# Other part lengths in a scatter-by-block graph layer, the limits judged inside the leftover sums, and another order in step 0

## The chip, the cores and the metric

The kernel runs on one core of a Trainium2 chip. The metric is the device time of one execution in microseconds (us). The core's engines are TensorE (PE, with its weight loads as PEld), VectorE (DVE), ScalarE (ACT) and GpSimd (POOL). SyncE (SP) issues most of the DMAs. Each engine works through its own list in order and meets the others at semaphores.

## The reference

Node features x (12500 x 64) pass one layer of edge attention over 200000 edges, which come sorted by dst, and then a residual and a layer norm:

```python
hidden_edge_emb = jnp.tanh(edge_emb @ W1 + b1) @ W2 + b2
msg = hidden_atom_emb[edge_list[:, 1]] * hidden_edge_emb
attn = jnp.exp(msg @ linear_coef)
dest = edge_list[:, 0]
num = jax.ops.segment_sum(msg * attn, dest, num_segments=n)
den = jax.ops.segment_sum(jnp.broadcast_to(attn, msg.shape), dest, num_segments=n)
return jnp.where(den > 0, num / den, num)
...
x = _layernorm(x + _L0_gnn_ref(x, edge_attr_64, ...), axis=-1)
```

`edge_list[:, 1]` is dst, so messages read x in sorted order; `edge_list[:, 0]` is src, a random node, so the sums go to random nodes.

## The kernel before

**Steps.** The edges are cut into 391 groups of 512, one per step. In step s, PE turns the edge features (`ed`), runs two layers (`h`, W2) and picks x rows through a one-hot matmul (`xg`). DVE multiplies them (`rows`) and sums the score. ACT takes exp and scales the rows (L932, `scale_rows`). PE also counts in `psRank` how many edges have gone to each block of 128 nodes, and DVE turns that into a row number per edge (`slot`, L1200). POOL then scatters the four rows of every partition to DRAM with four indirect DMAs (L649). Steps overlap: ACT finishes the rows of step s-2 in step s. There are eight buffers for rows and slots (UNROLL), so `slot` of step s waits until the scatters of step s-8 have landed.

**Parts.** The steps are grouped into six parts (STARTS). Each part has its own region in DRAM, with CAP x 128 rows for each of the 98 blocks. The middle of each block's room is cleared ahead with `zero`; FULL/2 rows at either side are not, since they are expected to be filled. `limits` holds what shows that this went well: no block over CAP x 128, no side under FULL/2. If a limit is broken, `flag_i` starts a second, general pass over all edges at the end.

**Units.** When a part is complete, its rows come back, two blocks (a unit) at a time: SP loads them (L588, `back_all`), DVE makes a pick matrix (L1245), PE adds by matmul (L827), DVE adds to `acc` (L1255). The units of part c are spread over later steps by hand: UNITS and LOOPS say how many units stand in which eight steps (an iteration) and in which half steps. SP issues a step's units in the middle of its own step, ahead of that step's loads of `ed` and `win`. The first unit of a part waits on SP for all scatters of that part and, since the buffer is shared, for all sums of the part before (`un.free`); everything that SP has to load for later steps stands behind it.

**Leftover sums.** 70 of the 98 blocks of part 4 and all of part 5 are left for the tail (`tail`, SUBS): first 20 pieces of four or three blocks of part 4 (picks L1245, sums L848, turned back L856, added L1300), then the last part (L867), and with it the finishing of the nodes (division, residual, norm, output). Between the last step and `tail`, DVE works out the limits (L1355 to L1369). PE works on at most four pieces whose picks are ready.

**Start.** DVE makes constants and the bias of the second layer (`make_bias`, L1065 to L1074), then step 0. ACT does the exp and the scaling of step 0's rows at the end of its step 1.

Of the kernel before, what the change touches and what calls it, by code (L numbers as in the profile page):

```python
# [14 lines left out]
P = 128  # L15
# [6 lines left out]
BIG = float(1 << 19)  # L22
UNROLL = 8
RING = 4
STARTS = (0, 100, 204, 284, 340, 375)
PARTS = len(STARTS)
CAP = (5, 5, 4, 3, 2, 1)
FULL = (384, 384, 288, 160, 96, 0)
RINGS = (6, 6, 8, 8, 12)
PICKS = (3, 3, 4, 5, 8)  # L30
UNITS = {13: ((0, 3, 8, 16),), 14: ((0, 6, 0, 16),), 21: ((0, 4, 0, 11),), 26: ((1, 3, 8, 16),), 27: ((1, 6, 0, 16),), 34: ((1, 4, 0, 11),),
         36: ((2, 4, 8, 16),), 37: ((2, 7, 0, 16),), 41: ((2, 7, 0, 16),), 42: ((2, 7, 0, 16),),
         43: ((3, 6, 8, 16),), 44: ((3, 12, 0, 16),), 45: ((3, 12, 0, 16),), 46: ((3, 12, 0, 16),), 47: ((3, 7, 0, 9),),
         48: ((4, 14, 0, 14),)}
AT_END = 35
LOOPS = {3: (9, None, 0, ((1, 10),)), 15: (6, 0, 6, ((2, 15),)), 28: (6, 1, 6, ((3, 14),)), 38: (3, 2, 8, ((4, 28), (5, 28)))}
LOOP_AT = (9, 9, 11, 0, 0)


@dataclass  # L40
# [13 lines left out]
def node_sums_kernel(nc, x, src, dst, edge, W1, b1, W2, b2, coef, out):  # L54
# [51 lines left out]
    with ExitStack() as ctx:  # L106
# [247 lines left out]
        def real(s):  # L354
            return not isinstance(s, int) or 0 <= s < NG
# [543 lines left out]
        def _(act):  # L899
# [35 lines left out]
            def step(s, u, i, middle):  # L935
                h = u % 2

                def keep_x():
                    act.wait_ge(x_made, s)
                    late(act, msg_ready, s - 2)  # L940
                    nc.scalar.copy(xg[:, 1 - h, :, :], psX[:, 0:J * D]).then_inc(x_ready, 1)  # L941

                if isinstance(s, int) and s == 1:
                    act.wait_ge(weights_in, 16 * 3)
                    keep_x()
                if real(s):
                    act.wait_ge(edT_made, s + 1)
                    late(act, h1_made, s - 1)
                    nc.scalar.copy(edT[:, h, :], psT[:, 0:2 * P]).then_inc(edT_ready, 1)  # L949
                if real(s - 1) and not (isinstance(s, int) and s == 1):  # L950
                    keep_x()
                if isinstance(s, int) and s == 0:
                    act.wait_ge(weights_in, 16 * 3)
                if isinstance(s, int) and s == 15:
                    act.wait_ge(low_ready, GT + 1)
                v = (u - 2) % UNROLL
                last = real(s - 2) and not (isinstance(s, int) and s == 2)
                if last:
                    attention(s - 2, v, h)
                if real(s):  # L960
                    act.wait_ge(h1_made, s + 1)
                    late(act, h2_made, s - 1)
                    nc.scalar.activation(h1[:, h, :], psH1[:, 0:2 * P], ACT.Tanh, bias=b1c[:, 0:1]).then_inc(h1_ready, 1)  # L963
                if last:
                    scale_rows(s - 2, v)
                if isinstance(s, int) and s == 0:
                    src_turned_back(0, SOON, P - SOON)
                    act.wait_ge(minus_ready, 1)
                    make_rel(0)
                if isinstance(s, int) and s == 1:  # L970
                    act.wait_ge(low_ready, 1)
                    attention(0, 0, 0)
                    scale_rows(0, 0)
# [81 lines left out]
        def _(dve):  # L1055
# [44 lines left out]
            nc.vector.tensor_scalar(drop_own[:, :], ident[:, :], -BIG, None, ALU.mult).then_inc(consts, 1)  # L1100
            nc.vector.tensor_copy(iota_p, iota_n[:, :]).then_inc(iota_kept, 1)
            nc.vector.memset(dst4[:, GT - 1, :], 0).then_inc(rest_padded, 1)
            make_bias()

            def split_src(k):

# [61 lines left out]
            def step(s, u, i, middle):  # L1168
# [3 lines left out]
                if isinstance(s, int) and s == 0:  # L1172
                    make_hot(0, 0)
                    dve.wait_ge(first_dst_in, 16)
                    nc.vector.tensor_scalar(first_base[:, :], first_dst[:, 0:2 * GE:GE], float(LAST_WINDOW), None, ALU.min).then_inc(first_based, 1)
                    dve.wait_ge(first_based, 1)
                    first_onehot(0)
                    dve.wait_ge(dst_in, 16)
                    bases(0, 1)
                    split_first(0, 0, 0, 2)  # L1180
                    split_second(0, 0, 2)
# [88 lines left out]
            def flush():  # L1270
                keep(waiting.pop(0))

            def tail():

                events = {}
                for a in range(len(SUBS)):
                    events.setdefault(a + 3 if a < LATE - 1 else a + 2, []).append((add_sums, a))
                for f, (b, n, a) in enumerate(FINISH):
                    k = a + 2
                    events.setdefault(k, []).append((finish_first, f))  # L1280
                    events.setdefault(min(k + 1, LATE + 17), []).append((finish_second, f))
                    events.setdefault(min(k + 3, LATE + 18), []).append((finish_third, f))
                for k in range(max(events) + 1):
                    if k < len(SUBS):
                        dve.wait_ge(back1_in[k % TR], (k // TR + 1) * 16)
# [65 lines left out]
                    i.then_inc(y_ready, 1)  # L1351

            run_steps(dve, step, put, flush, waiting)
            dve.wait_ge(part_counted, PARTS)
            link(nc.vector.tensor_tensor(both[0:1, :, :], counts[0:1, :, 0, :], counts[0:1, :, 1, :], ALU.add))  # L1355
            link(nc.vector.tensor_reduce(limits[0:1, 0:PARTS], both[0:1, :, :], AX.X, ALU.max))
            dve.wait_ge(viol_made, 1)
            nc.vector.tensor_reduce(limits[0:1, 2 * PARTS + 1:2 * PARTS + 2], early[0:1, :, :].rearrange("p d b -> p (d b)"), AX.X, ALU.max)
            nc.vector.tensor_tensor(both[0:1, :, :], counts[0:1, :, 0, :], counts[0:1, :, 1, :], ALU.min)
            nc.vector.tensor_reduce(limits[0:1, 2 * PARTS:2 * PARTS + 1], psRank[0:1, 0:2], AX.X, ALU.max)  # L1360
            dve.drain()
            link(nc.vector.tensor_reduce(limits[0:1, PARTS:2 * PARTS], both[0:1, :, 0:NB - 1], AX.X, ALU.min))
            nc.vector.tensor_scalar(limits[0:1, 2 * PARTS + 1:2 * PARTS + 2], limits[0:1, 2 * PARTS + 1:2 * PARTS + 2], float(FULL[0] // 2), None, ALU.is_gt)
            for c in range(PARTS):
                nc.vector.tensor_scalar(limits[0:1, c:c + 1], limits[0:1, c:c + 1], float(CAP[c] * P), None, ALU.is_gt)
                m = nc.vector.tensor_scalar(limits[0:1, PARTS + c:PARTS + c + 1], limits[0:1, PARTS + c:PARTS + c + 1], float(FULL[c] // 2), None, ALU.is_lt)
            link(m)
            link(nc.vector.tensor_reduce(limits[0:1, 0:1], limits[0:1, :], AX.X, ALU.max))
            nc.vector.tensor_scalar(flag_i[0:1, 0:1], limits[0:1, 0:1], 0.0, None, ALU.is_gt).then_inc(flag_ready, 1)  # L1369
            dve.wait_ge(sum_kept, TAIL)  # L1370
            dve.wait_ge(xres_in, 16 * (NF + 1))
            tail()
# [61 lines left out]
```

## Time and profile before

| | |
|---|---|
| median of 3 runs | 2110.33 us (2104.79 to 2113.41) |
| the profiled execution | 2104.5 us, of which 2102.6 us are its span |
| busy in the span | PE 83%, POOL 74%, DVE 69%, ACT 45% |
| mean granted TensorE clock | 0.867 of full speed |

Busy shares are means over the span. What bounds the kernel is read from who waits for whom in each stage: the start, the 391 steps, and the tail after them.

### The profile page before, as it was taken

The numbers are of one execution on the slowest core, as the hardware profiler recorded it, in microseconds if no ns is written. First come the engines' busy times: TensorE is split into PE (matmuls) and PEld (weight loads), VectorE is DVE, ScalarE is ACT, GpSimd is POOL, SyncE is SP. The second block draws the span as 40 slices with busy tenths as digits, with TensorE's granted clock in tenths as the row PEclk, the third lists the DMA queues.
The fourth block names the chain that finished last, engine by engine and source line by source line (L and its number), as shares of the span: only waits on it lengthen the run. The fifth ranks groups of instructions, "written<-read, shape, count | busy, mean of one in ns | idle before, by whom it ended". The sixth has DMA issues, their size and how long they took to land.

```text
span 2102.6 us, 52057 instructions
## 1 busy us (share of the span) xinstructions
PE 1741.0 (83%) x15750; PEld 1455.1 (69%) x15750; DVE 1448.9 (69%) x3417; ACT 953.6 (45%) x3763; POOL 1559.7 (74%) x1601
## 2 busy tenths in 40 slices
PE   7867777767889997977779898897889998999794
PEld 5645555545678886855567787785778886888694
DVE  7855555555668776755567787776778786877777
ACT  5644444444444443544444443445444454444335
POOL 5777777777777777777777777777777777777745
PEclk9987777888898999988798998988899898999795
DMA  6633333446455556433344655643567754544452
GB/s 188 174 99 96 108 101 98 109 106 155 135 149 151 153 146 175 115 84 89 81 132 128 168 162 136 181 111 85 151 166 184 188 140 126 154 134 118 122 127 67
DMA packets 318060, 278.01 MB, mean 132 GB/s; under 512 B 134700, under 2 KB 260863, under 8 KB 317899
## 3 DMA queue, kind: packets, MB, share of 16 engines
q1 hardware_dynamic: 251203, 213.18, 39.7%
q0 software_dynamic: 50048, 52.95, 7.8%
q10 hardware_dynamic: 16648, 9.92, 1.8%
q8 instruction: 78, 1.28, 0.3%
q14 instruction: 83, 0.68, 0.1%
HBM read 186.66 MB, written 89.21 MB: 131 GB/s over the span
## 4 chain that ended last, share of the span: by engine, by line
POOL 45%; PE 23%; issue 17%; DMA 6%; DVE 4%; ACT 2%; SPq 2%; POOLq 0%; DVEq 0%; ACTq 0%
POOL scattered_rows L649 45%; PE bank L827 7%; DMA scattered_rows<-rows,slot 5%; PE bank L761 4%; PE bank L778 3%; PE bank L771 2%; PE bank L848 2%; PE bank L752 1%; PE bank L759 1%; ACT rows L932 1%; PE bank L724 1%; PE bank L744 1%; DMA win<-in_x 1%; PE bank L726 1%; ACT sq L1001 1%
## 5 line engine op out<-in xcount | busy, mean ns | idle before, releaser
L649 POOL DMA_INDIRECT scattered_rows<-rows,slot x1564 | 1516.7, 970 | 494.4 <-issue 465.0
L1200 DVE TENSOR_REDUCE slot<-bank 128x4 uint32<-128x396 f32 x391 | 221.0, 565 | 456.7 <-DMA scattered_rows<-rows,slot 414.0
L827 PEld LDWEIGHTS bank<-back_all,index_f 128*128 128x128 f32 x3444 | 438.4, 202 | 20.4 <-issue 9.7
L827 PE MATMUL bank<-back_all,index_f 128*128 128x65 f32 x3444 | 434.4, 282 | 6.4 <-DVE acc L1255 6.2
L932 ACT ACTIVATE rows<-rows 128x64 f32<-128x64 f32 x1564 | 411.6, 337 | 0.1
L941 ACT COPY xg<-bank 128x256 f32<-128x256 f32 x391 | 145.6, 372 | 545.1 <-PE bank L771 519.9
L724 PE MATMUL bank<-hot,drop_own 128*128 128x396 bf16 x391 | 144.7, 370 | 270.4 <-DVE slot L1200 269.2
L949 ACT COPY edT<-bank 128x256 f32<-128x256 f32 x391 | 143.3, 367 | 483.8 <-PE bank L752 482.3
L761 PE MATMUL bank<-W2d,h 128*128 128x128 f32 x1564 | 320.0, 334 | 0.0
L778 PE MATMUL bank<-edT,W1d 128*128 128x256 f32 x782 | 298.0, 466 | 2.6 <-ACT edT L949 2.6
L724 PEld LDWEIGHTS bank<-hot,drop_own 128*128 128x128 bf16 x391 | 46.4, 119 | 340.6 <-DVE slot L1200 335.5
L761 PEld LDWEIGHTS bank<-W2d,h 128*128 128x128 f32 x1564 | 236.6, 217 | 55.8 <-issue 17.3
L1245 DVE TENSOR_TENSOR index_f<-bank,back_all 128x1280 f32<-128x1280 f32 (+3 forms) x210 | 261.1, 1244 | 0.4 <-issue 0.4
L1134 DVE TENSOR_TENSOR hot<-bank,block_b 128x396 bf16<-128x396 f32 x391 | 218.8, 560 | 0.0
L1157 DVE TENSOR_TENSOR rows<-bank,xg 128x256 f32<-128x256 f32 x391 | 163.5, 418 | 79.7 <-ACT xg L941 78.5
L771 PE MATMUL bank<-win,onehot 128*128 128x64 bf16 x1564 | 212.6, 206 | 0.0
L771 PE MATMUL bank<-rest,onehot 128*128 128x64 bf16 x1564 | 211.8, 207 | 0.0
L771 PE MATMUL bank<-win_low,onehot 128*128 128x64 bf16 x1564 | 211.0, 205 | 0.0
L963 ACT ACTIVATE h<-bank,b1c 128x256 f32<-128x256 f32 x391 | 184.9, 473 | 29.0 <-PE bank L778 28.3
L752 PE MATMUL bank<-ident,ed 128*128 128x128 f32 x782 | 176.1, 311 | 3.4 <-DMA ed<-in_edge_attr 3.4
L771 PEld LDWEIGHTS bank<-win,onehot 128*128 128x128 bf16 x1564 | 176.9, 119 | 0.0
L771 PEld LDWEIGHTS bank<-rest,onehot 128*128 128x128 bf16 x1564 | 172.1, 120 | 5.3
(146 smaller groups left out, 2874.3 us busy)
## 6 DMA issues: line engine op xcount, KB each, us to landing
ed<-in_edge_attr SPq DMA_DIRECT2D x390, 128.0 KB
rel_all<-relative_dst SPq DMA_DIRECT2D x194, 256.0 KB
back_all<-scattered_rows SPq DMA_DIRECT2D x98, 330.0 KB
scattered_rows<-rows,slot POOLq DMA_INDIRECT x1564
back_all<-scattered_rows SPq DMA_DIRECT2D x49, 264.0 KB
win<-in_x SPq DMA_DIRECT2D x391, 32.0 KB
back_all<-scattered_rows SPq DMA_DIRECT2D x49, 198.0 KB
scattered_rows<-zero ACTq DMA_DIRECT2D x14, 462.0 KB
```

The costliest lines, as they stand in the source:

```text
L649: nc.gpsimd.indirect_dma_start(out=rows_dram[:, :], out_offset=bass.IndirectOffsetOnAxis(ap=slot[:, v, j:j + 1], axis=0), in_=rows[:, v, j ...
L724: pe.matmul(psRank[:, 0:J * NBK], drop_own[:, :], o, start=False, stop=False, skip_group_check=True)
L752: m = pe.transpose(psT[:, a * P:a * P + P], ed[:, r, a * P:a * P + P], ident[:, :])
L761: m = pe.matmul(o[:, a * P:a * P + P], h1[:, h1_, a * P:a * P + P], W2d[:, :], start=False, stop=(a == 1))
L771: m = pe.matmul(psX[:, j * D:j * D + D], onehot[:, h1_, j:GE:J], pieces[k], start=(k == 0), stop=(k == 2))
L778: pe.matmul(psH1[:, 0:2 * P], W1d[:, :], edT[:, h, :], start=True, stop=True).then_inc(h1_made, 1)
L827: m = pe.matmul(psSums[un.half][:, b * ACC:(b + 1) * ACC], pick0[un.c][:, un.pick, b * CAP[un.c] + k, :], back0[un.c][:, un.v, b, k, 0:ACC ...
L932: m = nc.scalar.mul(rows[:, v, j, 0:D], rows[:, v, j, 0:D], rows[:, v, j, ATT:ATT + 1])
L963: nc.scalar.activation(h1[:, h, :], psH1[:, 0:2 * P], ACT.Tanh, bias=b1c[:, 0:1]).then_inc(h1_ready, 1)
L1134: nc.vector.tensor_tensor(hot[:, u % 2, :, :], iota_j, block_b[:, bass.ds(s * J, J)].rearrange("p (j a) -> p j a", a=1).to_broadcast([P, J ...
L1200: nc.vector.tensor_reduce(slot[:, u, :], psRank[:, 0:J * NBK].rearrange("p (j b) -> p j b", j=J), AX.X, ALU.max).then_inc(slot_ready, 1)
L1245: return nc.vector.tensor_tensor(to, iota_p.rearrange("p (a n) -> p a n", a=1).to_broadcast(shape), low.to_broadcast(shape), ALU.is_equal)
```

## The change

1. Parts of 98, 98, 82, 58, 38 and 17 steps take the place of 100, 104, 80, 56, 35 and 16. FULL and the tables of units and loops follow.
2. The limits are worked out by two functions that are called from `tail` at pieces 6 and 10.
3. In step 0, `make_bias` stands behind the first one-hot. In ACT's step 1, the exp and scaling of step 0's rows stand ahead of the tanh of step 1.

```diff
-STARTS = (0, 100, 204, 284, 340, 375)
+STARTS = (0, 98, 196, 278, 336, 374)
...
-FULL = (384, 384, 288, 160, 96, 0)
+FULL = (352, 352, 288, 192, 96, 0)
...
-         43: ((3, 6, 8, 16),), 44: ((3, 12, 0, 16),), 45: ((3, 12, 0, 16),), 46: ((3, 12, 0, 16),), 47: ((3, 7, 0, 9),),
-         48: ((4, 14, 0, 14),)}
+         43: ((3, 11, 0, 16),), 44: ((3, 11, 0, 16),), 45: ((3, 11, 0, 16),), 46: ((3, 11, 0, 16),), 47: ((3, 5, 0, 7), (4, 3, 12, 16)),
+         48: ((4, 11, 0, 14),)}
...
+                if isinstance(s, int) and s == 1:
+                    act.wait_ge(low_ready, 1)
+                    attention(0, 0, 0)
+                    scale_rows(0, 0)
                 if last:
                     attention(s - 2, v, h)
...
             nc.vector.memset(dst4[:, GT - 1, :], 0).then_inc(rest_padded, 1)
-            make_bias()
...
                     first_onehot(0)
+                    make_bias()
...
+            def find_limits(f):
+                dve.wait_ge(part_counted, PARTS)
...
+            def judge_limits(f):
...
             def tail():

-                events = {}
+                events = {6: [(find_limits, 0)], 10: [(judge_limits, 0)]}
```

The bodies of `find_limits` and `judge_limits` are the lines L1354 to L1369 of before, cut in two after L1362.

**DVE behind the last step.** Before (`acc` is the last sum of the steps, `index_f` the picks of the first pieces):

```order
L1255 TENSOR_TENSOR acc<-acc,bank 128x130 x3
L1355 TENSOR_TENSOR both<-counts 1x588
L1356 TENSOR_REDUCE limits<-both 1x6
L1358 TENSOR_REDUCE limits<-early 1x1
L1359 TENSOR_TENSOR both<-counts 1x588
L1360 TENSOR_REDUCE limits<-bank 1x1
L1362 TENSOR_REDUCE limits<-both 1x6
L1363 TENSOR_SCALAR limits<-limits 1x1
```

Now, from the pick of piece 6 on:

```order
L1245 TENSOR_TENSOR index_f<-bank,index_i 128x1024
L1275 TENSOR_TENSOR both<-counts 1x588
L1276 TENSOR_REDUCE limits<-both 1x6
L1278 TENSOR_REDUCE limits<-early 1x1
L1279 TENSOR_TENSOR both<-counts 1x588
L1280 TENSOR_REDUCE limits<-bank 1x1
L1282 TENSOR_REDUCE limits<-both 1x6
L1320 TENSOR_TENSOR acc<-acc,bank 128x195
L1245 TENSOR_TENSOR index_f<-bank,index_i 128x768
```

The first half of the limits now stands between the pick of piece 6 and the addition of piece 3, and the pick of piece 7 behind both; the second half stands in the same way behind the pick of piece 10.

**ACT in steps 1 and 2.** Before:

```order
L949 COPY edT<-bank 128x256
L963 ACTIVATE h<-bank,b1c 128x256
L926 COPY rows<-low_f 128x4
L927 ACTIVATE rows<-score 128x4
L932 ACTIVATE rows<-rows 128x64 x4
L949 COPY edT<-bank 128x256
```

Now:

```order
L949 COPY edT<-bank 128x256
L926 COPY rows<-low_f 128x4
L927 ACTIVATE rows<-score 128x4
L932 ACTIVATE rows<-rows 128x64 x4
L967 ACTIVATE h<-bank,b1c 128x256
L949 COPY edT<-bank 128x256
```

The six instructions of step 0's rows moved ahead of the tanh of step 1.

**SP at the first unit of part 4** (`back_all` of 128x2x132). Before, from step 382's loads on:

```order
L533 DMA ed<-in_edge_attr 128x256
L535 ISA
L535 DMA win<-in_x 128x64
L533 DMA ed<-in_edge_attr 128x256
L535 ISA
L535 DMA win<-in_x 128x64
L555 DMA rel_all<-relative_dst 128x1024
L588 DMA back_all<-scattered_rows 128x2x132
L529 TENSOR_LOAD base_row
```

Now, from step 380's loads on:

```order
L529 TENSOR_LOAD base_row
L529 ISA x8
L533 DMA ed<-in_edge_attr 128x256
L535 ISA
L535 DMA win<-in_x 128x64
L533 DMA ed<-in_edge_attr 128x256
L535 ISA
L535 DMA win<-in_x 128x64
L555 DMA rel_all<-relative_dst 128x1024
L588 DMA back_all<-scattered_rows 128x2x132
L533 DMA ed<-in_edge_attr 128x256
```

The wait of the first unit moved from ahead of step 384's loads to ahead of step 382's. The last unit of part 3 stands in step 379 where it stood in step 380.

## Rows read from the trace of the kernel before

**Rows 1.** The page: the span, and POOL's group (busy, mean ns, idle).

```profile
span 2102.6 us, 52057 instructions
...
L649 POOL DMA_INDIRECT scattered_rows<-rows,slot x1564 | 1516.7, 970 | 494.4 <-issue 465.0
```

**Rows 2.** Timeline of POOL: start, duration, idle before; steps 0, 1 and 390.

```profile
20.21 1.15 POOL L649 DMA_INDIRECT scattered_rows<-rows,slot  x1 [17.25 <-ACT rows L932]
...
26.02 0.97 POOL L649 DMA_INDIRECT scattered_rows<-rows,slot  x1 [0.84 <-ACT rows L932]
...
2013.09 0.97 POOL L649 DMA_INDIRECT scattered_rows<-rows,slot  x1 [0.30 <-issue]
```

**Rows 3.** Timelines of ACT and POOL: rows of step 384 made, and taken.

```profile
1965.53 1.05 ACT L932 ACTIVATE rows<-rows 128x64 f32<-128x64 f32 x4
...
1978.69 0.97 POOL L649 DMA_INDIRECT scattered_rows<-rows,slot  x1 [0.31 <-issue]
```

**Rows 4.** Timeline of the start, 11 to 21 us, all engines.

```profile
11.71 0.55 DVE L1118 TENSOR_SCALAR onehot<-back_all,first_base,part 128x512 bf16<-128x512 int32 x1
...
12.33 0.39 PE L759 MATMUL bank<-b2p,ones_b 3*128 3x256 bf16 x1
...
16.33 0.37 ACT L949 COPY edT<-bank 128x256 f32<-128x256 f32 x1 [1.35 <-PE bank L752]
...
17.49 0.47 ACT L963 ACTIVATE h<-bank,b1c 128x256 f32<-128x256 f32 x1 [0.79 <-PE bank L778]
...
18.18 1.06 ACT L932 ACTIVATE rows<-rows 128x64 f32<-128x64 f32 x4
...
19.99 0.56 DVE L1200 TENSOR_REDUCE slot<-bank 128x4 uint32<-128x396 f32 x1
```

**Rows 5.** Timeline of DVE between the last step and the picks.

```profile
1990.28 0.75 DVE L1355 TENSOR_TENSOR both<-counts 1x588 f32<-1x588 f32 x1
...
1993.81 0.14 DVE L1363 TENSOR_SCALAR limits<-limits 1x1 f32<-1x1 f32 x1
...
1995.01 4.08 DVE L1245 TENSOR_TENSOR index_f<-bank,index_i 128x1024 f32<-128x1024 f32 x4
```

**Rows 6.** Timeline of the leftover sums: picks of pieces 6 and 7, sum of 7, loads.

```profile
2005.40 1.22 DVE L1245 TENSOR_TENSOR index_f<-bank,index_i 128x1024 f32<-128x1024 f32 x1
...
2007.27 0.95 DVE L1245 TENSOR_TENSOR index_f<-bank,index_i 128x768 f32<-128x768 f32 x1
...
2010.29 1.48 PE L848 MATMUL bank<-index_f,index_i 128*65 128x128 f32 x12
...
2020.78 1.95 SPq L609 DMA_DIRECT2D index_i<-scattered_rows  x2
```

**Rows 7.** Timelines of PE, SP and DVE around the first unit of part 4.

```profile
1937.91 1.45 PE L827 MATMUL bank<-back_all,index_f 128*128 128x65 f32 x12
...
1939.46 0.38 SPq L588 DMA_DIRECT2D back_all<-scattered_rows  x1
...
1948.13 0.29 DVE L1143 TENSOR_TENSOR rest<-win 128x128 f32<-128x128 f32 x1 [5.66 <-DMA win<-in_x]
```

**Rows 8.** Timelines of POOL and DVE: steps 40 and 48, then 382 and 390.

```profile
228.96 0.97 POOL L649 DMA_INDIRECT scattered_rows<-rows,slot  x1 [0.30 <-issue]
...
231.18 0.57 DVE L1200 TENSOR_REDUCE slot<-bank 128x4 uint32<-128x396 f32 x1 [0.67 <-DMA scattered_rows<-rows,slot]
...
1972.33 0.97 POOL L649 DMA_INDIRECT scattered_rows<-rows,slot  x1 [0.30 <-issue]
...
1981.61 0.56 DVE L1200 TENSOR_REDUCE slot<-bank 128x4 uint32<-128x396 f32 x1
```

**Rows 9.** Windows: length, busy PE, PEld, DVE, ACT, POOL; granted clock, DMA share, GB/s.

```profile
1950.00:1955.00 5.00, 4.66 (x24) 4.08 (x25) 4.93 (x12) 1.63 (x6) 3.78 (x5) 0.50 0.77 201
...
1990.00:1996.30 6.30, 0.36 (x3) 0.27 (x2) 5.98 (x24) 0.00 (x0) 4.90 (x5) 0.50 0.08 27
1996.30:2001.30 5.00, 4.92 (x31) 4.95 (x32) 2.79 (x3) 0.58 (x1) 3.81 (x4) 0.65 0.15 38
```

More of the change, by code:

```diff
@@ L24 @@
 RING = 4
-STARTS = (0, 100, 204, 284, 340, 375)
+STARTS = (0, 98, 196, 278, 336, 374)
 PARTS = len(STARTS)
 CAP = (5, 5, 4, 3, 2, 1)
-FULL = (384, 384, 288, 160, 96, 0)
+FULL = (352, 352, 288, 192, 96, 0)
 RINGS = (6, 6, 8, 8, 12)
 PICKS = (3, 3, 4, 5, 8)
-UNITS = {13: ((0, 3, 8, 16),), 14: ((0, 6, 0, 16),), 21: ((0, 4, 0, 11),), 26: ((1, 3, 8, 16),), 27: ((1, 6, 0, 16),), 34: ((1, 4, 0, 11),),
-         36: ((2, 4, 8, 16),), 37: ((2, 7, 0, 16),), 41: ((2, 7, 0, 16),), 42: ((2, 7, 0, 16),),
-         43: ((3, 6, 8, 16),), 44: ((3, 12, 0, 16),), 45: ((3, 12, 0, 16),), 46: ((3, 12, 0, 16),), 47: ((3, 7, 0, 9),),
-         48: ((4, 14, 0, 14),)}
+UNITS = {13: ((0, 4, 4, 16),), 14: ((0, 6, 0, 16),), 21: ((0, 3, 0, 8),), 25: ((1, 3, 8, 16),), 26: ((1, 6, 0, 16),), 33: ((1, 4, 0, 11),),
+         35: ((2, 2, 12, 16),), 36: ((2, 8, 0, 16),), 40: ((2, 7, 0, 16),), 41: ((2, 7, 0, 16),), 42: ((2, 1, 0, 2),),
+         43: ((3, 11, 0, 16),), 44: ((3, 11, 0, 16),), 45: ((3, 11, 0, 16),), 46: ((3, 11, 0, 16),), 47: ((3, 5, 0, 7), (4, 3, 12, 16)),
+         48: ((4, 11, 0, 14),)}
 AT_END = 35
-LOOPS = {3: (9, None, 0, ((1, 10),)), 15: (6, 0, 6, ((2, 15),)), 28: (6, 1, 6, ((3, 14),)), 38: (3, 2, 8, ((4, 28), (5, 28)))}
-LOOP_AT = (9, 9, 11, 0, 0)
+LOOPS = {3: (9, None, 0, ((1, 10),)), 15: (6, 0, 6, ((2, 15),)), 27: (6, 1, 6, ((3, 14),)), 37: (3, 2, 8, ((4, 28), (5, 28)))}
+LOOP_AT = (10, 9, 10, 0, 0)
 @dataclass
@@ L969, in step @@
                     make_rel(0)
[L970 to L973, printed above, removed]
                 if isinstance(s, int) and s == CLEAR_AT:
@@ L1271, in flush @@
                 keep(waiting.pop(0))
+            def find_limits(f):
+                dve.wait_ge(part_counted, PARTS)
+                link(nc.vector.tensor_tensor(both[0:1, :, :], counts[0:1, :, 0, :], counts[0:1, :, 1, :], ALU.add))
+                link(nc.vector.tensor_reduce(limits[0:1, 0:PARTS], both[0:1, :, :], AX.X, ALU.max))
+                dve.wait_ge(viol_made, 1)
+                nc.vector.tensor_reduce(limits[0:1, 2 * PARTS + 1:2 * PARTS + 2], early[0:1, :, :].rearrange("p d b -> p (d b)"), AX.X, ALU.max)
+                nc.vector.tensor_tensor(both[0:1, :, :], counts[0:1, :, 0, :], counts[0:1, :, 1, :], ALU.min)
+                nc.vector.tensor_reduce(limits[0:1, 2 * PARTS:2 * PARTS + 1], psRank[0:1, 0:2], AX.X, ALU.max)
+                dve.drain()
+                link(nc.vector.tensor_reduce(limits[0:1, PARTS:2 * PARTS], both[0:1, :, 0:NB - 1], AX.X, ALU.min))
+            def judge_limits(f):
+                nc.vector.tensor_scalar(limits[0:1, 2 * PARTS + 1:2 * PARTS + 2], limits[0:1, 2 * PARTS + 1:2 * PARTS + 2], float(FULL[0] // 2), None, ALU.is_gt)
+                for c in range(PARTS):
+                    nc.vector.tensor_scalar(limits[0:1, c:c + 1], limits[0:1, c:c + 1], float(CAP[c] * P), None, ALU.is_gt)
+                    m = nc.vector.tensor_scalar(limits[0:1, PARTS + c:PARTS + c + 1], limits[0:1, PARTS + c:PARTS + c + 1], float(FULL[c] // 2), None, ALU.is_lt)
+                link(m)
+                link(nc.vector.tensor_reduce(limits[0:1, 0:1], limits[0:1, :], AX.X, ALU.max))
+                nc.vector.tensor_scalar(flag_i[0:1, 0:1], limits[0:1, 0:1], 0.0, None, ALU.is_gt).then_inc(flag_ready, 1)
             def tail():
-                events = {}
+                events = {6: [(find_limits, 0)], 10: [(judge_limits, 0)]}
                 for a in range(len(SUBS)):
@@ L1353, in _ @@
             run_steps(dve, step, put, flush, waiting)
[L1354 to L1369, printed above, removed]
             dve.wait_ge(sum_kept, TAIL)
```

## The prediction

> **What bounds the kernel now.** I read the page first. PE has the largest busy share, but the group to look at is POOL's: 1564 indirect scatters of 970 ns with 494 us of idle time before them, 465 us of it "issue" [rows 1]. Issue idle means that POOL waited for no other engine. POOL's timeline bears that out: from the first scatter at 20.21 us to the last at 2013.09 us there are 1563 intervals, and 1992.88 / 1563 = 1.275 us is the scatter with its 0.30 us of issue [rows 2]. The reader is to see that there is next to nothing else in these 1993 us: the one wait that stands out is 0.84 us ahead of step 1, of which 0.30 is the usual issue [rows 2]. So 391 steps cost 391 x 5.10 us, whatever PE and DVE do, as long as rows are ready in time. They are: the rows of step 384 were made at 1966.58 and taken at 1978.69 [rows 3], a stock of 12.1 us.
>
> The time is therefore three pieces: the first scatters, the scatter stage of fixed length, and the tail. The tail isn't bound by the last scatter. DVE reaches it while POOL still has some 24 us to scatter, works out the limits from 1990.28 to 1995.01 [rows 5], and only then makes the picks on which PE's leftover sums hang. From there PE runs from sum to sum until the last part, and the finishing follows. What starts the leftover sums earlier ends the kernel earlier.
>
> **The parts and the order of units.** The units are the same 49 per part 0 to 3 and 14 of part 4, with the same instructions; they stand elsewhere. In the scatter stage that costs nothing, since POOL's 5.10 us per step hide it, as long as the stock holds; without that cover, each us by which a row is late is a us of the end. The cleared middle of part 0's blocks grows from 256 to 288 rows and that of part 3's shrinks by as much; those transfers run beside POOL's scatters, which wait for part 0's only at step 20 and for each other part's at its start, and POOL's timeline shows no such wait now. I take 0.
>
> What counts is when DVE and PE leave the last step. The slot of step 390 is made at 1981.61, and the scatters of step 382, which alone must precede it, end at 1973.30: 8.3 us late [rows 8]. In a stretch without units the same lag was 231.18 - 229.93 = 1.25 us [rows 8]. So up to 7.0 us can be had here. Where does the lag come from? SP holds the first unit of part 4 until PE has made the last sums of part 3 (1937.91 + 1.45 us); its issue at 1939.46 follows at once, and DVE stands until 1948.13 for the x window queued behind it [rows 7]. Now three of part 4's units come before step 384 and three fewer from there on. A unit of part 4 has 8 matmuls; 12 of the same shape took 1.45 us [rows 7], so one costs PE 0.97 us and three give back 2.9 us. Against that, the wait stands one step nearer to the sums it waits for: last sum in step 381 and wait ahead of 382's loads, where it was 382 and 384. PE then has no step in stock. That is at most one step more of standing, 5.1 us. Part of it comes back: SP no longer reads eight registers between the first unit and the loads, and part 3's units are 11 per eight steps where 12 were, so the engines come to the wait less late. I take **-2.0 us**, between -7.0 (all the lag goes) and +5.1 (a whole step lost, nothing gained), nearer to the units' -2.9 than to either end, since that saving is certain and the rest cancels in part.
>
> Behind SP's wait stand the loads of all later steps; DVE and PE wait for those first, POOL only when its 12.1 us of stock are gone.
>
> **The limits.** They take 1995.01 - 1990.28 = 4.73 us off DVE's way to the first picks [rows 5]. They come back in two blocks: up to L1362, 3.53 us, and the rest, 1.20 us. At piece 6 DVE ends the pick at 2006.62, and the pick of piece 7 starts at 2007.27, is done at 2008.22, while PE wants it at 2010.29 [rows 6]. With the first block between, DVE is free at 2006.62 + 3.53 = 2010.15. Then come the addition of piece 3, which fits into the 0.65 us between the two picks, and the pick of 7 (0.95): done between 2011.1 and 2011.75. PE waits 0.8 to 1.5 us, and I take 1.1. After that a pick of 0.95 us stands against a sum of 1.48 us [rows 6], so DVE's lead grows back by piece 10, where the 1.20 us fit in. PE's transposes, which wait for the additions, stand behind the same 1.1 us; ACT's copies between them are short. Sum: -4.73 + 1.1 = **-3.6 us**, between -4.7 (all hidden) and -1.2 (the first block comes back whole). The gain reaches the end if the loads follow: each is issued when the sum seven pieces back is made, and the pieces of the last part also need all scatters. The first of those is the second of the pair that begins at 2020.78 [rows 6], the last scatter ends at 2014.06 [rows 2]; there is room for some 6 us.
>
> PE's clock was at half (0.50) from 1990 to 1996.3 and averaged 0.65 in the 5 us after [rows 9]: of the first sums, (1 - 0.65) / 0.5 = 70% of 5 us ran at 1.2 GHz, which cost some 1.7 us. The Trainium skill (TensorE: Matmul & The Clock Gate, Part 1: The HAM clock gate) says that the slow clock is the default and activity releases it. By that rule a PE that starts its sums 4.7 us sooner may keep the fast clock, and the sum would be 1.7 us lower. By the row it would not: the clock is at half over the whole window from 1990.0, so it fell before the limits began at 1990.28. I leave it out.
>
> **Step 0.** make_bias moves behind a block that ends at 12.26; PE takes the bias at 12.33 [rows 4]. Swapped, the bias itself ends at 12.26, since the DVE work ahead is the same. So nothing is gained or lost: PE counts earlier and then waits for the bias. ACT's edT copy ends at 16.70; the block moved ahead took 17.96 to 19.24 = 1.28 us [rows 4]. The rows of step 0 come at 17.98, and the first scatter 1.26 us earlier, at 18.95. The tanh of step 1 starts at 17.98 where it was 17.49: 0.5 us later. But POOL then waits for step 1, at 26.02, whose rows hang on DVE, which comes to the slot of step 2 only at 19.99 [rows 4] with the x rows of that step behind it. So the start of the steady pace stays: **0**, between -1.3 (step 1 follows) and +0.5 (the later tanh reaches it).
>
> **Sum.** 0 - 2.0 - 3.6 = -5.6 us on the profiled execution: 2104.5 to 2098.9. The median of the runs lies 5.8 us above that execution, so 2110.3 - 5.6 = 2104.7, and I say **2105 us**. Bounds: -1.3 - 7.0 - 4.7 = -13.0 and 0.5 + 5.1 - 1.2 = +4.4, so 2097.3 to 2114.7. About 0.5%, 10.6 us, is what a measurement of this kernel can tell from no change: the forecast lies within it.
>
> **Rivals.**
> - *All three ends.* The lag goes, the limits are wholly hidden, and step 1 follows: -13.0, 2097. For it: the lag was 1.25 us where nothing stood in the way. Against it: the wait at part 4's first unit has less cover than before. Chance 15%.
> - *Given back.* The stall ahead of step 382 costs its whole step (+5.1 - 2.9 = +2.2) and the first block returns all its 3.5 us (-1.2): +1.0, 2111. For it: DVE stood 5.66 us on that wait already [rows 7] and the slow clock followed, 0.50 in 1950 to 1955 [rows 9]. Chance 19%.
> - *Slower: POOL runs out of rows.* SP's wait ahead of step 382 holds the loads; once the added standing exceeds the 12.1 us in stock [rows 3], POOL waits, and all beyond is added. For 0.5% slower the stall must grow by 12.1 + 10.6 = 23 us, to 2121 and more. One step of lost cover is 5.1, so it takes a second hold-up behind the first. Chance 4%.
> - *A limit breaks.* Part 2 now has 82 x 512 / 97.7 = 430 rows per block on average, with room for 512, four times the root of 430 away. If one did overflow, the general pass would run: 1600 rounds with three indirect transfers of 0.97 us or more, over 4600 us on top. Chance 1%.
>
> **How the numbers follow.** The forecast has 61%. Within 0.5% are it and "given back", 80%; faster are the three ends, 15%; slower the last two, 5%. The range leaves out those last two and the outer part of the first: 2098 to 2112.
>
> **What would show it.** In the profile after: POOL's intervals still 1.275 us with no wait beyond issue after step 1; first scatter at about 19.0, step 1 still at 26.0; picks of the leftover sums straight behind the last acc addition, some 6 to 7 us earlier than 1995.0; one wait of PE of about 1 us at piece 7; the slot of step 390 less than 8.3 us behind the scatters of 382. A wait of POOL for ACT's rows anywhere in steps 374 to 391, or a longer start, would make it wrong.

## The result, and the profile after

| | before | after |
|---|---|---|
| median of 6 runs each | 2107.09 us (2101.08 to 2113.41) | 2098.53 us (2094.47 to 2099.72) |
| the profiled execution | 2104.5 us, span 2102.6 | 2099.48 us, span 2097.7 |

The ratio after to before is 0.9956, 95% interval 0.9938 to 0.9973: 9.3 us faster, between 5.7 and 13.1 (the two medians differ by 8.6). That is less than the 0.5% (10.6 us) inside which the forecast put it, but the interval excludes no change, so the kernel is faster. The forecast was -5.6 us.

The page after, lines as in [rows 1]:

```profile
span 2097.7 us, 52049 instructions
...
L649 POOL DMA_INDIRECT scattered_rows<-rows,slot x1564 | 1517.8, 970 | 494.5 <-issue 465.7
```

The scatters are as they were: as many, as long, with the same idle time. POOL's timeline, steps 0, 1 and 390, answers to [rows 2]:

```profile
18.95 1.21 POOL L649 DMA_INDIRECT scattered_rows<-rows,slot  x1 [16.05 <-ACT rows L932]
...
26.10 0.97 POOL L649 DMA_INDIRECT scattered_rows<-rows,slot  x1 [2.13 <-ACT rows L932]
...
2014.23 0.97 POOL L649 DMA_INDIRECT scattered_rows<-rows,slot  x1 [0.30 <-issue]
```

The first scatter starts 1.26 us earlier, and POOL gives it back in a wait of 2.13 us ahead of step 1. The stage ends at 2015.20, where it was 2014.06. So nothing of the gain is in the scatters. It is behind them, as POOL's last scatter of step 382 and DVE's timeline show (with [rows 5, 8]):

```profile
1972.53 0.97 POOL L649 DMA_INDIRECT scattered_rows<-rows,slot  x1 [0.30 <-issue]
```

```profile
1980.01 0.57 DVE L1200 TENSOR_REDUCE slot<-bank 128x4 uint32<-128x396 f32 x1
...
1988.63 0.29 DVE L1255 TENSOR_TENSOR acc<-acc,bank 128x130 f32<-128x130 f32 x1 [1.06 <-PE bank L827]
1988.96 4.09 DVE L1245 TENSOR_TENSOR index_f<-bank,index_i 128x1024 f32<-128x1024 f32 x4
```

DVE makes the slot of step 390 at 1980.01, 6.5 us behind the end of the scatters of step 382 (8.3 before), and the picks of the leftover sums follow the last `acc` at once, at 1988.96, where the limits had put them at 1995.01. The limits are now in the leftover sums, here at pieces 6 and 7, DVE and then PE (with [rows 6]):

```profile
1999.18 1.22 DVE L1245 TENSOR_TENSOR index_f<-bank,index_i 128x1024 f32<-128x1024 f32 x1
2000.32 0.75 DVE L1275 TENSOR_TENSOR both<-counts 1x588 f32<-1x588 f32 x1
...
2003.06 0.75 DVE L1282 TENSOR_REDUCE limits<-both 1x6 f32<-1x582 f32 x1
2003.84 0.36 DVE L1320 TENSOR_TENSOR acc<-acc,bank 128x195 f32<-128x195 f32 x1
2004.11 0.95 DVE L1245 TENSOR_TENSOR index_f<-bank,index_i 128x768 f32<-128x768 f32 x1
```

```profile
2004.34 0.37 PE L856 MATMUL bank<-ident,hiT 65*128 65x65 f32 x3 [0.30 <-DVE acc L1320]
2005.21 1.06 PE L848 MATMUL bank<-index_f,index_i 128*65 128x128 f32 x8 [0.49 <-DVE index_f L1245]
```

PE waits 0.30 + 0.49 us there, the one hole in its leftover sums that the kernel before does not have. The first unit of part 4 (timelines of SP and DVE, with [rows 7]) still stops DVE, 5.84 us after 5.66, but SP's issue is 4.9 us ahead of DVE's next work instead of 8.7:

```profile
1931.57 0.38 SPq L588 DMA_DIRECT2D back_all<-scattered_rows  x1
```

```profile
1936.45 0.29 DVE L1142 TENSOR_TENSOR rest<-win 128x128 f32<-128x128 f32 x1 [5.84 <-PE bank L771]
```

**Reading the span as three pieces.** The span can be cut into the end of the scatters, the lag of step 390 (its slot, less the end of the scatters of step 382), and a rest that holds the tail. The rest is what remains, so the three always add up; what they are good for is to see which one an edit moves. Worked out from the profiles:

| profile | scatters end | lag | rest | span |
|---|---|---|---|---|
| before | 2014.06 | 8.31 | 80.2 | 2102.6 |
| before, second profile | 2014.58 | 13.40 | 81.0 | 2109.0 |
| before, third profile | 2014.27 | 9.49 | 80.2 | 2103.9 |
| limits alone | 2015.74 | 7.16 | 76.4 | 2099.3 |
| parts alone | 2015.44 | 2.45 | 79.5 | 2097.4 |
| after | 2015.20 | 6.51 | 75.9 | 2097.7 |

The rest falls by some 4 us where the limits are moved and only there: over all twenty profiles it is 74.2 to 76.5 us with the limits in the leftover sums and 79.2 to 81.0 without. The lag falls where the parts are changed, but it is another one in each execution, and below it falls in profiles of a kernel that is no faster.

### The profile page after: what moved, and what is told of

It is laid out like the page before. It is cut to its first block, busy times and chain, and to the rows that moved or that the text cites. A ratio compares the mean times of both kernels' runs of the same rounds, so it can differ in the third digit from the quotient of the medians.

```text
span 2097.7 us, 52049 instructions
## 1 busy us (share of the span) xinstructions
PE 1745.4 (83%) x15750; PEld 1458.8 (70%) x15750; DVE 1447.3 (69%) x3417; ACT 954.8 (46%) x3763; POOL 1560.7 (74%) x1601
## 4 chain that ended last, share of the span: by engine, by line
POOL 44%; PE 25%; issue 16%; DMA 5%; DVE 4%; ACT 2%; SPq 1%; POOLq 0%; DVEq 0%; ACTq 0%
POOL scattered_rows L649 44%; PE bank L827 8%; DMA scattered_rows<-rows,slot 4%; PE bank L761 4%; PE bank L778 3%; PE bank L771 2%; PE bank L848 2%; PE bank L752 1%; PE bank L759 1%; PE bank L724 1%; ACT rows L932 1%; PE bank L744 1%; PE bank L726 1%; ACT sq L1001 1%; DVE index_f L1245 1%
```

## The experiments: the change in its three parts

The kernel before was timed beside each group of runs. Its median was 2106.11, 2111.14, 2108.33, 2106.16 and 2106.27 us in the five groups, so medians of different groups can't be compared. The differences given are worked out from the ratio to before in the same group.

**Limits alone.** Before, with the two functions called from the leftover sums:

```diff
-                events = {}
+                events = {6: [(find_limits, 0)], 10: [(judge_limits, 0)]}
```

> Before, with the limits alone moved into the leftover sums (pieces 6 and 10). Theory A (the terms have the forecast sizes, and the 3 us by which the medians differ from the forecast are scatter of the runs): -3.6 us, ratio 0.9983; the first leftover pick stands within 0.1 us of the last acc addition, PE's sums from first to last take 1.0 us longer than the 37.1 us of before. Theory B (the new parts are worth more than -2): the same -3.6 here. Theory C (the order in step 0 is worth more than 0): the same. If the median falls by 6 us or more, the limits are the mis-sized term.

Measured: 2102.75 us, ratio 0.9982 (0.9970 to 0.9994), -3.8 us (-6.3 to -1.3). The term of -3.6 holds.

**Parts alone.** Before, with the new STARTS, FULL, UNITS, LOOPS and LOOP_AT:

```diff
-STARTS = (0, 100, 204, 284, 340, 375)
+STARTS = (0, 98, 196, 278, 336, 374)
```

> Before, with the parts, FULL and unit tables of the changed kernel alone. Theory A: -2.0 us, ratio 0.9990. Theory B: -5 us or more, ratio 0.9976 or lower, by a slot of step 390 that stands nearer to the scatters of step 382 (8.3 us in the profile of before, 6.5 in that of the changed kernel). Theory C: -2.0.

Measured: 2102.16 us, ratio 0.9975 (0.9961 to 0.9988), -5.3 us (-8.2 to -2.5). The slot of step 390 follows the scatters of step 382 by 2.45 us, so close that the slot of step 389 even stood waiting for scatters. POOL and DVE of this kernel:

```profile
1973.19 0.97 POOL L649 DMA_INDIRECT scattered_rows<-rows,slot  x1 [0.30 <-issue]
```

```profile
1973.08 0.57 DVE L1200 TENSOR_REDUCE slot<-bank 128x4 uint32<-128x396 f32 x1 [1.76 <-DMA scattered_rows<-rows,slot]
...
1976.61 0.56 DVE L1200 TENSOR_REDUCE slot<-bank 128x4 uint32<-128x396 f32 x1
```

**Step 0 alone.** `make_bias` behind `first_onehot(0)`, ACT's step 0 ahead of the tanh of step 1:

> Before, with the order in step 0 alone (make_bias behind the first one-hot, the exp and scaling of step 0's rows ahead of the tanh of step 1). Theories A and B: 0 us; the first scatter at 19.0, step 1 still at 26.0 to 26.1, since step 1 hangs on DVE's slot of step 2. Theory C: -1.3 us or more, with step 1's scatter earlier than 26.0.

Measured: 2107.77 us, ratio 1.0006 (0.9994 to 1.0018). No effect, as forecast. Its profile shows something else, with the old lengths: POOL ran out of rows once, at step 327.

```profile
1690.98 0.96 POOL L649 DMA_INDIRECT scattered_rows<-rows,slot  x1 [3.67 <-ACT rows L932]
```

**Parts and step 0.** The changed kernel with the limits back between the last step and `tail`:

> The changed kernel with the limits back between the last step and the leftover sums. Theory A: -2.0 us against before; Theory B: -5; Theory C: -3.3. If the three edits add up, this run and the limits alone together give the -8.6 us of the whole change.

Measured: 2101.33 us, ratio 0.9976 (0.9966 to 0.9987), -5.1 us. The three terms are -3.8, -5.3 and +1.3, sum -7.8; the whole was -9.3 (-13.1 to -5.7). They add up within their intervals. What stays open is why the parts give -5.3 and not -2.0.

## The experiments: where the parts gain

**Units of part 4 early (theory T1), in the old lengths.**

```diff
-         43: ((3, 6, 8, 16),), 44: ((3, 12, 0, 16),), 45: ((3, 12, 0, 16),), 46: ((3, 12, 0, 16),), 47: ((3, 7, 0, 9),),
-         48: ((4, 14, 0, 14),)}
+         43: ((3, 6, 8, 16),), 44: ((3, 12, 0, 16),), 45: ((3, 12, 0, 16),), 46: ((3, 12, 0, 16),), 47: ((3, 7, 0, 7), (4, 3, 12, 16)),
+         48: ((4, 11, 0, 14),)}
```

The edit also ends part 3's last 7 units in step 379, where they ended in step 380. The work from step 376 on stays the same.

> Before, with the old parts, where the last 7 units of part 3 end in step 379 and the first 3 units of part 4 come in steps 382 and 383, so 11 stand from 384 on: the end of the unit table alone. Theory T1 (the new parts gain by the place of part 4's units: three fewer behind step 384, and fewer loads between SP's wait and the x window that DVE stands for): about -5 us, ratio 0.9976, and the slot of step 390 stands 2 to 6.5 us behind the scatters of step 382 where it was 7.2 to 11.0. Theory T2 (they gain by the part lengths, that is by part 3's 11 units per eight steps): within 1.5 us of before, and the lag stays at 7 or more.

Measured: 2109.28 us, ratio 1.0001 (0.9986 to 1.0016), 0 us (-3.0 to +3.4). T1's -5 us falls: the three units that the prediction counted give nothing that shows, though a gain of 2 us lies within the interval. Yet the lag in its profile was 3.8 us. That profile was of its fastest execution, 2101.12 us, and shows how little one profile says of the median here.

**Units of part 4 late, in the changed kernel.** `47: ((3, 5, 0, 9),), 48: ((4, 14, 0, 14),)`:

> The changed kernel with the end of its unit table as before: part 3's last 5 units end in step 380, all 14 units of part 4 stand from step 384 on. T1: the limits' -3.8 us are left of the whole -9.3, so ratio 0.998 against before, with a lag of step 390's slot of 7 us or more. T2: as the changed kernel, ratio 0.9956, lag 2 to 6.5 us.

Measured: 2104.00 us, ratio 0.9964 (0.9951 to 0.9977), -7.6 us (-10.3 to -4.9). That is near the whole change's -9.3, and more than the limits' -3.8 that T1 would leave: the lengths, with the places of part 3's units that go with them, gain more than the place of part 4's units.

**Zeroing part 5 earlier (theory S), in the old lengths.** After the wait of 3.67 us above, a starved POOL was the next suspect:

```diff
-LOOPS = {3: (9, None, 0, ((1, 10),)), 15: (6, 0, 6, ((2, 15),)), 28: (6, 1, 6, ((3, 14),)), 38: (3, 2, 8, ((4, 28), (5, 28)))}
+LOOPS = {3: (9, None, 0, ((1, 10),)), 15: (6, 0, 6, ((2, 15),)), 28: (6, 1, 6, ((3, 14), (5, 14))), 38: (3, 2, 8, ((4, 28),))}
```

> The kernel before with one thing moved: the zeroing of part 5's 98 blocks is issued in the unit loop of part 1 (14 blocks an iteration, steps 224 to 271) instead of the unit loop of part 2 (28 blocks an iteration beside part 4's 28, steps 304 to 327). Parts, units, limits and step 0 stay. Theory S (in the old parts the scatter engine runs out of ready rows near step 327 in many executions, because the unit loop with both zeroings ends there): the least stock near step 327 stays above 12 us (11.5 in the profile of before, 0.8 with a wait of 3.44 us in that of the step 0 order alone), the scatter engine waits nowhere after step 1, and the time falls by most of what the new parts gave, -3 to -5 us, with runs closer together. Rival L (only the lag of VectorE at the last steps counts, and the zeroing is hidden): within 1.5 us of before. A gain of less than 1.5 us with a stock above 12 us speaks for L.

Measured: 2105.29 us, ratio 0.9988 (0.9972 to 1.0003), -2.5 us. The stock near step 327 was 14.1 us in its profile, so the edit did what it should, but the lag at step 390 was 9.3 us and the time is between the two theories.

**The kernel before again**, unchanged, one execution:

> The kernel before once more, unchanged, for a second profile of it. Theory S: the stock near step 327 is another one than 11.5 us (it differs from execution to execution), and if this execution is one of 2106 us or more, the scatter engine waits there, or VectorE leaves the last step 10 us or more behind. Rival L: the stock there is 10 us or more again, whatever the time, and a longer time comes from somewhere else.

Measured: 2110.93 us. The stock at step 327 was 5.5 us, half of the first profile's, and still POOL waited for no rows there. The scatters ended at 2014.58, 0.5 us later than in the first profile. But the lag was 13.4 us; POOL, then DVE:

```profile
1972.16 0.97 POOL L649 DMA_INDIRECT scattered_rows<-rows,slot  x1 [0.30 <-issue]
```

```profile
1986.53 0.56 DVE L1200 TENSOR_REDUCE slot<-bank 128x4 uint32<-128x396 f32 x1
```

Its windows show where the lag came from (length, busy PE, PEld, DVE, ACT, POOL, then the granted clock):

```profile
1890.00:1895.00 5.00, 3.38 (x17) 3.20 (x18) 4.86 (x12) 1.09 (x5) 3.78 (x5) 0.62 0.49 136
1895.00:1900.00 5.00, 5.00 (x28) 4.57 (x27) 2.49 (x6) 0.37 (x1) 3.78 (x5) 0.50 0.09 27
1900.00:1905.00 5.00, 4.41 (x25) 2.51 (x23) 1.68 (x5) 2.00 (x8) 3.78 (x5) 0.50 0.39 97
1905.00:1910.00 5.00, 5.00 (x30) 4.58 (x29) 2.49 (x5) 0.37 (x1) 3.78 (x5) 0.50 0.37 123
1910.00:1915.00 5.00, 5.00 (x32) 4.58 (x30) 2.73 (x7) 2.00 (x8) 3.78 (x5) 0.50 0.37 99
1915.00:1920.00 5.00, 5.00 (x33) 4.60 (x31) 2.38 (x5) 0.37 (x1) 3.78 (x5) 0.50 0.08 27
1920.00:1925.00 5.00, 5.00 (x49) 4.46 (x46) 3.64 (x8) 2.37 (x9) 3.78 (x5) 0.81 0.55 127
```

PE had stood 2.00 us for DVE's `acc` up to 1891.62, and the clock fell in that pause. From 1895 to 1920 PE was then granted half its clock, 1.2 GHz, though it was busy almost throughout; DVE, busy for 1.7 to 2.7 us of 5, stood waiting for PE, in part directly and in part through ACT, which waited for PE. The lag went from 4.3 us at step 374 to 16.8 at step 377. In the first profile the clock from 1885 to 1925 is below 0.9 in one window alone (0.74, 1905 to 1910), and the lag went from 5.4 to 7.9 us. Theory S falls as the main cause of this slow execution; the lag is what differs.

**Both edits at once, in the old lengths** (units early, zeroing early):

> The kernel before (old part lengths) with two edits at once, each alone within 0.3% of no change: part 4's first 3 units at steps 382 and 383 (before that none before step 384) and part 5's zeroing in the unit loop of part 1. Theory S+L (two leaks in the old parts, either of which can spoil an execution: the scatter engine starved near step 327, and a lag of 7 to 13 us of VectorE at step 390; the new lengths mend both): both must be mended before the median falls, so now -4 to -6 us, the whole of what the new parts gave, and runs closer together. Theory P (it is the lengths themselves: which steps the boundaries stand at): the sum of the two alone, -1 to -3 us. Rival Z (nothing of the two counts): within 1 us.

Measured: 2103.43 us, ratio 0.9987 (0.9973 to 1.0002), -2.7 us (-5.7 to +0.4): near the sum of the two alone, as theory P has it. The interval excludes neither the -4 to -6 of S+L nor no gain.

**Three more profiles**, one execution each: units early a second and a third time, and the kernel before a third time.

> The kernel with part 4's units early alone, a second profile; its first was of the fastest of its 12 executions (2101.12 us, median 2109.28), with a lag of 3.8 us at step 390 and a stock of 4.0 us at step 327. Theory S+L: where this execution takes 2106 us or more, either the scatter engine waits near step 327 (scatters end 2 us or more later), or the lag at step 390 is 8 us or more; the span less that lag and that wait stays 2093 to 2097 us. If it is slow with neither, there is a third place.

> The same kernel, a third profile, to the same end: of the time above 2101 us, how much is the wait of the scatter engine near step 327 and how much the lag at step 390.

> The kernel before, a third profile: the two before it had lags of 8.3 and 13.4 us at step 390, no wait of the scatter engine after step 1, and spans of 2102.6 and 2109.0 us. Theory S+L: span less lag and less any wait near step 327 is again 2094 to 2096 us.

Measured: 2107.07, 2104.64 and 2105.84 us, with lags of 5.73, 7.81 and 9.49 us, and no wait for rows near step 327. Span less lag was 2099.5, 2095.0 and 2094.4. The first breaks the expectation: there is a third place. Its scatters themselves ended at 2020.03, without waiting. Its page:

```profile
L649 POOL DMA_INDIRECT scattered_rows<-rows,slot x1564 | 1523.1, 974 | 494.0 <-issue 463.2
```

A scatter took 974 ns instead of 970 on average, and 1564 x 4 ns are some 6 us (by the busy times, 1523.1 - 1516.7 = 6.4). It does not come from the code: the same kernel has 971 and 970 ns in its other two profiles.

**Five units behind step 376, in the old lengths (theory U).** The gain of VectorE on the scatters between steps 376 and 382 (by how much the lag falls) was 0.6 to 4.0 us in the six profiles with the old lengths and late units, where 7 units of part 3 stand in the eight steps from 376, and 7.4 us in the changed kernel with late units, where 5 do. So the 7 were made 5, nothing else:

```diff
-         43: ((3, 6, 8, 16),), 44: ((3, 12, 0, 16),), 45: ((3, 12, 0, 16),), 46: ((3, 12, 0, 16),), 47: ((3, 7, 0, 9),),
+         43: ((3, 6, 8, 16),), 44: ((3, 13, 0, 16),), 45: ((3, 13, 0, 16),), 46: ((3, 12, 0, 16),), 47: ((3, 5, 0, 9),),
```

> The kernel before with its old lengths, and part 3's 49 units spread 6, 13, 13, 12, 5 over the last five groups of 8 steps, not 6, 12, 12, 12, 7; part 4's 14 units behind step 384 as before. In the profiles VectorE gained 0.7 to 3.9 us on the scatters between steps 376 and 382 with 7 units there, and 7.3 us with 5 units (the kernel with late units). Theory U (the two units taken out of steps 376 to 380 are what the new lengths are worth): lag at step 390 of 4 to 7 us instead of 7 to 13, and a time of -3 to -5 us, with old lengths. Rival B (the boundary at step 374, not 375, and the calmer steps 320 to 360 are what counts): within 1.5 us of before, lag 7 us or more. The two units added at steps 352 to 367 could cost as much there as they free, if the lag of those steps reaches the end: then the lag at step 374 is 2 us or more above the 3 to 6 us of before.

Measured: 2103.00 us, ratio 0.9977 (0.9966 to 0.9987), -4.8 us (-7.2 to -2.7). With the old lengths, this has about what the new lengths gave (-5.3). The profiled execution is its slowest, 2110.72 us, where the other eleven are 2101.5 to 2105.18; in it the clock was 0.50 far ahead of the end, and the lag was still 12.9 us at step 390. Windows, then POOL, then DVE:

```profile
1785.00:1790.00 5.00, 5.00 (x30) 4.42 (x29) 1.78 (x6) 0.97 (x5) 3.78 (x5) 0.50 0.47 153
...
1800.00:1805.00 5.00, 5.00 (x28) 4.14 (x28) 2.69 (x6) 1.21 (x5) 3.78 (x5) 0.50 0.51 146
1805.00:1810.00 5.00, 5.00 (x51) 4.74 (x49) 3.64 (x10) 2.37 (x9) 3.78 (x5) 0.89 0.50 124
```

```profile
1973.01 0.97 POOL L649 DMA_INDIRECT scattered_rows<-rows,slot  x1 [0.30 <-issue]
```

```profile
1986.91 0.56 DVE L1200 TENSOR_REDUCE slot<-bank 128x4 uint32<-128x396 f32 x1
```

Even in this one, VectorE gained 6.2 us between steps 376 and 382 (from 18.6 to 12.4), about twice what it did with 7 units. The lag expected, 4 to 7 us, was not seen in this one profile. At step 374 the lag was 13.5 us, more than 2 us above the 3 to 6 of before, which is the sign named ahead for the two added units costing as much as they free; since it was 18.0 us at step 356 already, behind the stretch at half clock, this profile can't tell the one from the other. The time and the rate are what speak for U.

**Seven units, in the new lengths.** The parts alone, with 11, 11, 10, 10, 7 units of part 3 and part 4's 14 units late:

> The reverse: the new lengths (parts alone, limits and step 0 as before) with 11, 11, 10, 10, 7 units of part 3, so 7 in steps 376 to 380 as in the kernel before, and all 14 of part 4 behind step 384. Theory U: lag at step 390 of 7 to 10 us, and the gain of the new lengths (-5.3 us) shrinks to within 1.5 us of before. Rival B: lag under 5 us and -4 to -6 us, as with 5 units.

Measured: 2104.32 us, ratio 0.9983 (0.9971 to 0.9994), -3.6 us (-6.1 to -1.3). The lag was 7.4 us, as U has it, and VectorE gained 4.4 us from step 376 to 382; but in time two thirds of the gain stayed. This lies between U and B and decides for neither: the interval overlaps both that of the parts alone and U's bound of 1.5 us. Beside the 7 units it also has part 4's units late, which the parts alone have not.

## The experiments: a better version

Two changes to the changed kernel, then both, then both with part 5's zeroing earlier. The first cuts the first block of the limits in three:

```diff
-                events = {6: [(find_limits, 0)], 10: [(judge_limits, 0)]}
+                events = {5: [(most_rows, 0)], 8: [(smaller_sides, 0)], 11: [(fewest_rows, 0)], 14: [(judge_limits, 0)]}
```

> The changed kernel with the first block of the limits cut in three, at pieces 5, 8 and 11, and the judging at 14. If PE's one wait of 1.4 us at piece 7 is the length of that block, it goes: PE's sums from the first to the last part's take 37.1 us as in the profile of before, where the changed kernel has 38.1, and the time is 1.0 us below the changed kernel: ratio 0.995. Rival: DVE has no room for 4.7 us more anywhere among the pieces, and PE waits as long in several places; 38.1 us and ratio 0.9956.

Measured: 2101.35 us, ratio 0.9952 (0.9937 to 0.9966). PE's hole at piece 7 is gone: from the first leftover sum to the first of the last part it is 36.99 us instead of 38.13 (37.14 in the kernel before). In time that can't be told from the changed kernel's 0.9956.

```diff
-                if isinstance(s, int) and s == 1:
+                if isinstance(s, int) and s == 3:
                     split_src(1)
```

> The changed kernel with the splitting of the second lot of source numbers (1.3 us of DVE, first used in step 32) moved from the end of DVE's step 1 to the end of its step 3. If step 1's scatter hangs on DVE's slot of step 2, behind that split, as the prediction had it, step 1 starts at 24.8 us or earlier where it was 26.1, and the earlier first scatter of the changed kernel pays: -1.2 us against it, ratio 0.995. Rival: step 1 hangs on ACT's tanh and the x rows behind it, and the scatter of step 1 stays at 26.0 to 26.1.

Measured: 2102.00 us, ratio 0.9954 (0.9940 to 0.9969), as the whole change. Step 1 is scattered at 25.36 instead of 26.10, where 24.8 or earlier was expected. Part of that is an earlier first scatter: from the first scatter to step 1 it is 6.89 us instead of 7.15, and POOL still waits 1.91 us for step 1:

```profile
25.36 0.97 POOL L649 DMA_INDIRECT scattered_rows<-rows,slot  x1 [1.91 <-ACT rows L932]
```

> The changed kernel with the limits cut in three places of the leftover sums and split_src(1) of step 1 moved to step 3. Both were seen alone: the first takes TensorE's gap at piece 7 away (1.2 us of the path), the second brings step 1's scatter 0.7 us forward. If they add up: 1.5 to 2 us under the changed kernel, which is ratio 0.994 to 0.995 against before. If what comes forward at step 1 is waited away later, as the stage of the scatters would then end where it did: 1.2 us under the changed kernel.

> The one with both edits, and part 5's zeroing moved into the unit loop of part 1 as well. Theory S: in the new parts the stock near step 319 never fell below 5.4 us and the scatter engine did not wait there, so lighter zeroing has nothing to give back: within 1.5 us of the kernel without it, the stock near step 319 at over 10 us. If the new parts still lose something there in executions that no profile showed, it is 2 us or more faster.

Measured: 2096.59 us for both, ratio 0.9943 (0.9924 to 0.9961), and 2097.17 us with the zeroing, 0.9948 (0.9930 to 0.9966). The first has the lowest ratio of all and the shortest profiled span, 2092.2 us. It beats the kernel before; against the changed kernel the intervals overlap, so that it beats that too isn't shown.

## Why the prediction was wrong

**The step that failed** is the term of the parts, put at -2.0 us. Alone it measured -5.3 (-8.2 to -2.5). Of the 6.5 us between 2105 and 2098.5, that is some 3.3; the other 3.2 are the level: the three runs of before shown had 2110.33, the six of the comparison 2107.09. Both errors point the same way, which is how the measured 2098.53 came to the very edge of the range of 2098 to 2112.

- *The reading of the lag.* Its 8.3 us were taken from one execution. Six profiles with the old lengths and late units have 7.2, 8.3, 9.3, 9.5, 11.0 and 13.4, mean 9.8; eight with the new lengths and 5 units have 2.5 to 6.5, mean 4.0. The difference, 5.8 us, is the size of the gain, and the bound of -7.0 held all of it; the value chosen didn't. But that agreement is no proof: the three profiles of units early have 3.8, 5.7 and 7.8, mean 5.8, which by the same reading would be a gain of 4 us, and that kernel measured none (-3.0 to +3.4).
- *The reason for the choice.* It was three units of part 4 fewer behind step 384, 2.9 us of PE, a saving that the prediction called certain. Moved forward in the old table, these three gave 0 (-3.0 to +3.4), and moved back in the changed kernel they took nothing that shows: they only go from behind step 384 to behind step 382, so the work from step 376 on is as before. What the runs showed in its place are the two units of part 3 fewer behind step 376: alone, in the old lengths, -4.8 us. The prediction had seen that part 3's units are 11 per eight steps where they were 12, and let it cancel against the wait. In the profile of after the wait did not grow: DVE's stop was 5.84 us where it was 5.66, and none of the +5.1 allowed for it came. By [rows 7], 12 sums of part 3 took PE 1.45 us, two units 2.9; the gain between steps 376 and 382 rose by 3.5 (from a mean of 3.3 in seven profiles with 7 units to 6.8 in two with 5, all with late units). The rest isn't settled, and neither is why 3.6 us of gain stayed with 7 units in the new lengths: there the cause of the parts' gain is open.
- *"So 391 steps cost 391 x 5.10 us, whatever PE and DVE do."* Held in the two profiles compared: 2014.06 and 2015.20. It is not a constant, though: 970 or 974 ns for a scatter, by the execution, move the stage's end by some 6 us (2014.06 and 2020.03).

**What held.** The limits: -3.6 forecast, -3.8 measured; PE's wait at piece 7 forecast at 0.8 to 1.5 us and taken as 1.1, seen at 0.79. Step 0: 0 forecast, +1.3 (-1.3 to +3.8) measured; the first scatter at 18.95, step 1 at 26.10 where 18.95 and 26.02 were named. That step 1 hangs on DVE's slot of step 2 is a part of the reason only: with the DVE work ahead of it gone, step 1 stood 6.89 us behind the first scatter instead of 7.15, and 6.25 in the kernel with both edits, where POOL waits 1.29 us instead of 2.13. The picks follow the last `acc` at once, 6.05 us earlier; 6 to 7 was forecast.

**The rivals.** The lag did not vanish in the profile of after (6.5 us), PE waited at piece 7, and step 1 did not follow, so "all three ends" is not what happened, though the time came within 2 us of its 2097. "Given back" did not happen: DVE's stop at the first unit was as long as before. POOL ran out of rows in one profile, at step 327 of the old lengths and not ahead of step 382, and in none of the new. No limit broke: the general pass would have added thousands of us.

**The clock at the first sums.** Windows of after, as in [rows 9]:

```profile
1984.00:1990.30 6.30, 3.50 (x37) 3.17 (x36) 4.56 (x13) 3.28 (x15) 4.80 (x5) 0.97 0.09 27
1990.30:1995.30 5.00, 4.97 (x34) 5.00 (x35) 2.74 (x3) 0.78 (x2) 3.86 (x4) 0.69 0.18 45
```

PE was granted 0.69 in the first 5 us of the sums, where it was 0.65 before. In windows of 1 us the clock is 0.98 from 1989 to 1990 and 0.50 from 1990 to 1993, while PE stood 1.56 us up to the first sum at 1990.33. So it fell ahead of the sums, as the prediction expected, though PE's pause there was 1.56 us instead of 6.02; nearly all of the 1.7 us that the prediction left out were not to be had. From 1994 to 1997 the clock is 1.00, with PE busy throughout. The Trainium skill (TensorE: Matmul & The Clock Gate, Part 1: The HAM clock gate) says that the slow clock is the default and that activity releases it. The start of these sums agrees; the second profile of the kernel before does not, with 0.50 from 1895 to 1920 and PE busy 4.41 to 5.00 us of each 5, and there the measurement decides.

## What to carry to other kernels

A span that several engines make is best cut into pieces at events that they pass (here the end of the scatters, the lag of VectorE behind them, and the tail); then one can see in which piece an edit gains. Where a lag is still being worked off when the loop ends, count the work from there to the end: here three units moved within the last fifteen steps gained nothing that showed, while two units moved out of them, some twenty steps forward, gained 4.8 us. And a term that rests on such a lag needs more than one execution: here it was 8.3, 9.5 and 13.4 us for the same code.

## What was not expected of the hardware

- TensorE was granted 0.50 of its clock, 1.2 GHz, for 25 us on end (1895 to 1920) while it was busy 4.4 to 5.0 us of each 5, in one profiled execution of three of the same kernel. The lag grew by 12.5 us over it, where it grew by 2.5 in the first profile. The kernel with five units has another such stretch, 1780 to 1805.
- An indirect scatter of 128 rows took 970 or 971 ns on average in fifteen of the twenty profiles and 972 to 974 in the other five; over 1564 scatters, 4 ns are some 6 us, more than most edits here are worth.
